# First numbers of tiles from a stepped table in place of a rewritten table of destinations

**Profiler page.** The page is one execution under the profiler, slowest core; times in us unless marked ns, Lnnn a source line. Parts: engine busy times, 40 slices in busy tenths (PEclk is TensorE's granted clock), DMA queues, the critical chain, the costliest instruction groups (busy, mean ns, idle before and its releaser), DMA issues. The chain is left out here.

```text
span 4228.6 us, 94148 instructions
## 1 busy us (share of the span) xinstructions
PE 3502.2 (83%) x20637; PEld 2390.7 (57%) x20638; DVE 2992.9 (71%) x11952; ACT 2188.8 (52%) x6957; POOL 1542.6 (36%) x1256
## 2 busy tenths in 40 slices
PE   5877882698889899995997898688888888888883
PEld 2377772333333344443445344588888888888883
DVE  8899987698888888886003002688878887887775
ACT  2178884266677788885002001455555555555554
POOL 0078874000000000001002001377777777777770
PEclk8855555699999999997999999899999999999996
DMA  2011113001111222221983885355555555555551
GB/s 49 1 11 14 16 17 84 10 35 44 62 70 79 88 97 93 97 92 60 329 304 134 312 304 190 122 149 151 151 150 153 152 151 149 152 151 150 150 148 42
DMA packets 276477, 498.31 MB, mean 118 GB/s; under 512 B 92440, under 2 KB 192943, under 8 KB 276255
## 3 DMA queue, kind: packets, MB, share of 16 engines
q1 hardware_dynamic: 209922, 347.11, 24.7%
q0 software_dynamic: 66336, 149.10, 13.1%
HBM read 391.18 MB, written 104.89 MB: 117 GB/s over the span
## 5 line engine op out<-in xcount | busy, mean ns | idle before, releaser
L1706 POOL DMA_INDIRECT xs<-edge_table,ea_row_stage x1088 | 1087.3, 999 | 348.1 <-issue 329.6
L1257 PE MATMUL a_agg_ps<-a_adj_ring,parts 128*128 128x512 f16 (+1 forms) x2548 | 523.9, 369 | 45.9 <-DMA a_adj_ring<-adjacency 45.9
L1926 ACT ACTIVATE slot_dst<-ea_onehot,ea_mask 128x128 f32<-128x128 f16 x1632 | 535.8, 399 | 13.2
L1056 PE MATMUL ab_agg_ps<-ab_adj_stage,parts 128*128 128x512 f16 x1911 | 529.4, 387 | 0.0
L1880 PE MATMUL ea_psz<-parts,ea_onehot_t 128*128 x2176 | 310.3, 287 | 205.0 <-issue 186.9
L1920 ACT ACTIVATE ea_mask<-ea_dot,b 128x4 f32<-128x4 f32 x408 | 121.3, 297 | 673.0 <-DVE slot_src L1831 670.2
L1397 POOL TENSOR_TENSOR parts<-xs,parts 128x896 f16<-128x896 f32 x7 | 13.2, 1881 | 1225.7 <-ACT parts L1391 1225.7
L441 POOL DMA_INDIRECT records<-both_parts,record_row x98 | 352.8, 3600 | 293.7 <-ACT both_parts L467 271.0
L1129 ACT ACTIVATE ab_src_off<-iota,ab_neg_src 128x128 f16<-128x128 f16 x712 | 282.2, 396 | 305.5 <-issue 141.1
L1891 PE MATMUL ea_psa<-xs,slot_dst 128*128 128x129 f32 x3264 | 438.3, 278 | 1.7 <-ACT slot_dst L1926 1.7
L1257 PEld LDWEIGHTS a_agg_ps<-a_adj_ring,parts 128*128 128x128 f16 x2548 | 242.3, 98 | 327.7 <-DMA a_adj_ring<-adjacency 46.7
(11 more groups left out here) (391 smaller groups left out, 6436.3 us busy)
## 6 DMA issues: line engine op xcount, KB each, us to landing
a_adj_ring<-adjacency SPq DMA_DIRECT2D x182, 896.0 KB, 4.6
ea_low_rows<-low_rows SPq DMA_DIRECT2D x411, 128.0 KB
adjacency<-ab_adj_stage SPq DMA_DIRECT2D x91, 512.0 KB, 2.6
adjacency<-ab_adj_stage SPq DMA_DIRECT2D x91, 384.0 KB, 2.3
ea_near_rows<-near_rows SPq DMA_DIRECT2D x137, 128.0 KB
xs<-edge_table,ea_row_stage POOLq DMA_INDIRECT x1088
edge_table<-vx SPq DMA_DIRECT2D x12, 512.0 KB, 2.9
ea_row_stage<-row_columns SPq DMA_DIRECT2D x272, 2.0 KB
```

Of the source, the lines that this page charges most:

```text
L1056: ins = nc.tensor.matmul(agg_ps[:, :], lhs(r, t), stage[:, k, :], start=start and r == 0, stop=stop and r == parts - 1)
L1257: ins = nc.tensor.matmul(ps[:, h, 0:width], lhs(r, t), ring[:, g % SLOTS, k * DB:k * DB + width], start=t == 0 and r == 0, stop=t == NT - ...
L1706: nc.gpsimd.indirect_dma_start(got[:, h, g, k, 0:ROW], None, m.table, bass.IndirectOffsetOnAxis(ap=row_s[:, h, g, k:k + 1], axis=0)).then_ ...
L1926: ins = nc.scalar.activation(hot_m[:, g, k, :], hot[:, h, g, :, k], ACT.Copy, scale=mask[:, g, k:k + 1])
```

**Timings so far.**

| what | value |
|---|---|
| time, median of three | 4231.91 us (4231.89 to 4236.5) |
| profiled execution: time, span | 4230.36 us, 4228.6 us |
| busy over the span | PE 83%, DVE 71%, ACT 52%, POOL 36% |
| granted TensorE clock, mean | 0.892 of full |
| stretch of the stage `ab_` | about 800 to 1930 us |

**Reference program.**

```
def _L1_gnn_ref(feat, w_neigh, w_self, b_self, src, dst):
    h = jnp.einsum('ni,oi->no', feat, w_neigh)
    msg = h[src]
    summed = jax.ops.segment_sum(msg, dst, num_segments=N_NODES)
    deg = jax.ops.segment_sum(jnp.ones((src.shape[0],), feat.dtype), dst, num_segments=N_NODES)
    h_neigh = summed / jnp.maximum(deg, 1.0)[:, None]
    rst = jnp.einsum('ni,oi->no', feat, w_self) + b_self + h_neigh
    return rst
```

**Patch.** A table `window_begins` of 49 numbers, t x 8192 - 512 for tile t, is made by GpSimd. VectorE adds 512 to it at the beginning of each window, behind the load of steps of the first group, and a destination one-hot adds the tile's entry, read from SBUF, where it added the constant t x 8192. The table `slot_dst` stays as it is, so its rewriting between windows and its restoring at the end are gone. A semaphore is given one extra count ahead of the loop, so that one wait serves the first window too.

```diff
--- before.py
+++ after.py
@@ -987,8 +987,9 @@
         s_hot_f, s_hot_m, s_hot_l, s_used_m, s_taken = (
             [sem(f"{n}{k}") for k in range(TG)] for n in ("hot_first", "hot_middle", "hot_last", "used_middle", "taken"))
         neg_src = sb("neg_src", [P, 2 * SCP], F32)
+        begins = sb("window_begins", [P, NT], F32)
         off_src = sb("src_off", [P, TG - ACT_FROM, 3, P], F16)
-        s_neg = sem("neg")
+        s_neg, s_begins = sem("neg"), sem("begins")
         s_src_f, s_src_m, s_src_l, s_off_f, s_off_m, s_off_l = (
             [sem(f"{n}{k}") for k in range(TG)] for n in ("src_first", "src_middle", "src_last", "off_first", "off_middle", "off_last"))
         HALVES = ((0, 4), (4, TG))
@@ -1013,6 +1014,10 @@
                 steps = list(two[a * (TG + 1):(a + 1) * (TG + 1)])
                 row[g + a] = steps[0:TG] + [count(eng, steps[TG])]
 
+        @block.gpsimd
+        def _(gp):
+            nc.gpsimd.iota(begins[:, :], pattern=[[SPAN, NT]], base=-DB, channel_multiplier=0, allow_small_or_imprecise_dtypes=True).then_inc(s_begins, 1)
+
         @block.vector
         def _(dve):
             with when(dve, m):
@@ -1021,14 +1026,20 @@
                     c = nc.s_assert_within(c, 0, 2 * SCP - 1, skip_runtime_bounds_check_because="a cell begins at most at SC, and takes at most SC steps")
                     if k < ACT_FROM:
                         nc.vector.tensor_scalar(src[:, k, :], m.iota128h[:, :], m.slot_src[:, bass.ds(c, 1)], None, ALU.is_equal)
-                    return nc.vector.tensor_scalar(dst[:, k, :], m.iota512[:, :], float(t * SPAN), m.slot_dst[:, bass.ds(c, 1)], ALU.add, ALU.is_equal)
+                    return nc.vector.tensor_scalar(dst[:, k, :], m.iota512[:, :], begins[:, t:t + 1], m.slot_dst[:, bass.ds(c, 1)], ALU.add, ALU.is_equal)
 
                 nc.vector.tensor_scalar(neg_src[:, :], m.slot_src[:, :], -1.0, None, ALU.mult).then_inc(s_neg, 1)
+                dve.wait_ge(s_begins, 1)
+                dve.sem_inc(s_hot_l[TG - 1], 1)
                 with dve.Fori(0, NB) as b:
                     row = {}
                     for g in range(NG):
                         if g % 2 or g == 0:
                             two_rows(dve, row, b * NG + (g + g % 2), g + g % 2)
+                        if g == 0:
+                            dve.wait_ge(s_hot_l[TG - 1], b * NG + 1)
+                            nc.vector.tensor_scalar(begins[:, :], begins[:, :], float(DB), None, ALU.add).then_inc(s_v, 1)
+                            dve.wait_ge(s_v, b + 1)
                         shift, begin, end = row[g + 1], row[g][TG], row[g + 1][TG]
                         dve.wait_ge(s_used_f, b * NG + (g + 1))
                         for k in range(TG):
@@ -1040,12 +1051,6 @@
                         dve.wait_ge(s_full, b * NT + (g + 1) * TG)
                         for k in range(TG):
                             hots(k, g * TG + k, shift[k] + end, src_l, dst_l).then_inc(s_hot_l[k], 1)
-
-                    dve.wait_ge(s_hot_l[TG - 1], b * NG + NG)
-                    nc.vector.tensor_scalar(m.slot_dst[:, :], m.slot_dst[:, :], -float(DB), None, ALU.add).then_inc(s_v, 1)
-                    dve.wait_ge(s_v, b + 1)
-                nc.vector.tensor_scalar(m.slot_dst[:, :], m.slot_dst[:, :], float(NB * DB), None, ALU.add).then_inc(s_v, 1)
-                dve.wait_ge(s_v, NB + 1)
 
         @block.tensor
         def _(pe):
@@ -1076,7 +1081,7 @@
                                 pe.wait_ge(s_src_m[k], i)
                             nc.tensor.matmul(ps[:, k, :], src_m[:, k, :], dst_m[:, k, :], start=False, stop=False).then_inc(s_used_m[k], 1)
                     for k in range(TG):
-                        pe.wait_ge(s_hot_l[k], n)
+                        pe.wait_ge(s_hot_l[k], n + 1 if k == TG - 1 else n)
                         if k >= ACT_FROM:
                             pe.wait_ge(s_src_l[k], n)
                         nc.tensor.matmul(ps[:, k, :], src_l[:, k, :], dst_l[:, k, :], start=False, stop=True).then_inc(s_full, 1)
```

**Outcome.** The edit cost 0.69% of the run time.

The change made the kernel slower: 4264.91 us median (4259.82 to 4270.68, 9 runs) against 4233.65 us (4231.13 to 4245.53, 10 runs) on the same chip, a ratio of 1.0069 with a 95% interval of 1.0059 to 1.0079. That is 31 us. The profiled execution took 4267.5 us with a span of 4265.8 us, and its mean granted clock is 0.892, as before.

The account below looks back on a forecast made before the run. In the adjacency stage VectorE was taken to bound early windows, TensorE by a little late ones; 12 x 4.9 = 59 us less at jumps, 40 us taken, the second scalar free: 4232 - 40 = 4192 us, range 4172 to 4268 us.

Parts of the forecast that it names:

- the jump between windows: VectorE, adjacency stage: each of twelve jumps costs 2.3 us in place of 7.2 us, 59 us less in all.
- about 40 us of it would reach the end: Whole kernel: of the 59 us less on VectorE at the jumps, 40 us come off the time.
- TensorE sets the pace in the late windows: Adjacency stage: VectorE sets the pace in early windows, TensorE by a little in late ones.
- the price put on the second scalar: 2492 destination one-hots: a second scalar from SBUF, fetched together with the first, costs nothing; held likelier.
- The price of the first scalar: VectorE one-hots: the first scalar from SBUF costs 65 ns, 312 ns against 247 ns at 384 elements.
- The rival named in the prediction: Destination one-hots: each scalar fetched by itself, 162 us more on VectorE, 55 us left, 4287 us; slower had chance 0.25.
- The 42.0 us of 38 waits ahead of first one-hots: VectorE, odd groups: read as the uncovered rest of loads of steps, 1.1 us each.
- the 1.1 us of loads that stay uncovered at a jump: VectorE at a jump: part of a load of steps not hidden under queued one-hots, 1.1 us of the 2.3 us.
- an estimate of 1.2 us for the turn of the loop, the step and its wait: VectorE at a jump: loop turn, 49-element step and its wait add 1.2 us to the 2.3 us.

**Why the prediction was wrong.**

The prediction was 4192 us, faster by 40 us, with a range of 4172 to 4268 us. The kernel became 31 us slower (4264.91 against 4233.65 us): inside the range, on the side that had a chance of 0.25.

The main cause: a destination one-hot now reads two scalars from SBUF, its column of the table of destinations and its tile's first number, and each of the two costs VectorE its own 0.06 us. The 2492 one-hots of the stage each take 0.06 us longer (the next instruction starts 0.32 us behind them where it started 0.26 us behind), 150 us in all on VectorE. Against that stand 54 us less at the jumps between windows and some 60 us less in which VectorE waits for TensorE; the stage grew by 36 us in the traces. With the second scalar alone, everything else as before, the kernel took 4308.8 us, 80 us more than the kernel before on the same chip.

Step by step:

- That the jump between windows would become much cheaper was right. The forecast was 59 us less over twelve jumps (7.2 to 2.3 us each). The 7.2 us is that of one early jump; the seven late ones took 6.4 to 6.6 us, and the average was 6.7 us. The trace shows 54 us less: 57.7 us of idle time and twelve rewritings of 1.89 us became 21.2 us of idle time and twelve steps of 0.44 us.
- That about 40 us of it would reach the end was right, and so was the reading that TensorE sets the pace in the late windows. With the new order and the step, but the constant kept in the one-hot (every window then compares with the first window's destinations, in the same number of instructions), the kernel took 4193.7 us, 36 us less than the kernel before on the same chip; 30 us of it were gained by the start of the seventh window of thirteen. The loss in the changed kernel lies in the early windows too: it was 31 us behind at the start of the seventh window and 32 us at the start of the thirteenth.
- The step that failed was the price put on the second scalar, which was nothing: "If the second is fetched together with the first it costs nothing, which I hold likelier." The price of the first scalar, 65 ns, had been read about rightly from rows of three groups (a form without one starts the next instruction 61 ns sooner). No row of before had an instruction with two scalars from SBUF, and the free second one was chosen without any row that spoke for it. Forms with two, one and no such scalar in one kernel took 417, 356 and 299 ns: the second costs what the first does. The price of the first was the nearest measured number, and it was within 5 ns of the truth for the second, 61 ns.
- The rival named in the prediction, each scalar fetched by itself, had the mechanism (162 us, measured 150 us) and ended at 4287 us, 22 us too high. It let VectorE's waits for TensorE take up 48 us. The 42.0 us of 38 waits ahead of first one-hots were read as loads of steps that stand out by 1.1 us. They were waits for TensorE: each such one-hot started 0.16 us behind the product that freed its buffer, and 23 of the 38 belong to groups that load nothing. They fell to 11.8 us once VectorE had become slower. In all 54 us of waits for TensorE went (90.4 to 36.6 us).
- That reading also gave the 1.1 us of loads that stay uncovered at a jump, to which the prediction added an estimate of 1.2 us for the turn of the loop, the step and its wait. The turn alone takes 2.8 to 3.7 us in the changed kernel and the load 1.1 us; the queued one-hots cover 2.9 us of the two, so that 1.8 us of idle time stay (2.5 us with the faster one-hots of the constant), and step and wait are 0.44 us. It was luck that the sum of 2.3 us came close to the 2.2 us of the changed kernel.

The Trainium skill, "Vector Engine (DVE) Microarchitecture Reference", section 5.2, puts the fixed cost of an instruction in a stream at about 75 ns, measured with 32-bit elements. This case comes near it for the form with two constants: 0.20 us between starts, less 512 elements at the 0.26 ns an element that the one-hots of before show (133 ns), leaves 67 ns. With one scalar from SBUF 0.26 us leave 127 ns, and with two 0.32 us leave about 190 ns.

**What to carry to other kernels.**

Count how often the cheaper thing is paid against how often the dearer one was: twelve rewritings of 1.9 us were bought off with 60 ns in each of 2492 instructions on an engine that sets the pace in about half of the windows. Take a scalar read from SBUF as a cost of its own in a short VectorE instruction, one for each scalar, until a row shows otherwise. Where a loop's turn and a load of registers stand between two phases, put what waits for the engine's last instruction behind them: with the rewriting kept and only moved so, a jump fell from 6.7 to 4.6 us on average. Ask in which stretches the engine that you relieve or burden sets the pace: with cheap jumps and dearer one-hots together, six late windows took 412.6 us where they had taken 411.5 us.

**What the runs showed of the hardware beyond the question.**

The turn of a loop is dear on VectorE's sequencer. From the branch at the end of a window to the next instruction pass 2.7 to 3.1 us in the kernel before and 2.8 to 3.7 us in the changed one, and the load of 16 step counts behind it takes 1.1 to 1.6 us. What fills the turn was not tested.

With the second scalar alone the recorded durations of VectorE's instructions grew in long stretches without a wait, a destination one-hot from 405 up to 741 ns and a source one-hot from 246 up to 580 ns, while the starts stayed 0.16 and 0.32 us apart; behind a jump they were short again (0.25 and 0.41 us). In such a stretch a duration says how long an instruction was open, not what it costs the engine. Why it grew in this kernel and not in the changed one, with the same instructions, was not tested.
